# Which tables are gathered in the first and last steps of an embedding tower on one core: table 1 in the first step, four instead of five in the last

## The chip, the cores and the metric

The kernel runs on one core of a Trainium2 chip. The metric is the device time of one execution in microseconds; several executions are timed, and the median stands. A profile of one further execution shows what each engine did: TensorE (PE), VectorE (DVE), ScalarE (ACT), GpSimd (POOL) and the queue of SyncE (SP), which here only issues transfers.

## The reference

For each of 2048 samples, one row of 128 numbers is looked up in each of 26 tables. Together with the sample's own row (`r_bottom_output`) these are 27 features. All 351 products of two different features go, with the sample's own row, into a small network of three layers.

```python
e = jnp.stack([tbl_0[ids[:, 0]], tbl_1[ids[:, 1]], ..., tbl_25[ids[:, 25]]], axis=1)
all_emb = jnp.concatenate([bottom_output[:, None, :], embeddings], axis=1)
gram = jnp.einsum('bfd,bgd->bfg', all_emb, all_emb)
z = gram[:, _TRIU_I, _TRIU_J]
h = jnp.concatenate([z, r_bottom_output], axis=1)
h = jnp.maximum(h @ W_top1 + b_top1, 0.0)
h = jnp.maximum(h @ W_top2 + b_top2, 0.0)
y = h @ W_top3
```

All numbers are 32-bit floats. Nine of the tables are small (1000 or 1250 rows); the others have up to 125000.

## The kernel before

The 2048 samples are 16 tiles of 128. A step takes a pair of tiles (slot 0 and slot 1), so there are eight steps, 0 to 7. TensorE runs a loop over the steps; what differs in the first or last step is chosen by a branch. The other engines have all steps written out.

**Two ways to look up a row.** The 17 large tables are gathered: POOL issues one indirect transfer for 128 rows of one table (line 285), and TensorE transposes them in groups of up to four tables (`transpose_group`, entries T of the list `RING`; five groups for each slot). The nine small tables, numbered 0 to 8 in the list `OH`, are kept in SBUF and read by matmul: VectorE compares the ids with the row numbers and so makes a one-hot tile (`make_onehot`, line 547), and TensorE multiplies the table by it (`read_table`, line 313; entries A). "Table 1" is number 1 of this list. Tables 0 to 4 have 1250 rows, ten blocks of 125; tables 5 to 8 have 1000 rows, eight blocks. Matmuls take a rounded type here, so a table is kept as two halves, `table_hi` (rounded) and `table_lo` (what the rounding left), and one reading is two matmuls a block: 20 or 16. There are two one-hot buffers; table m uses buffer m mod 2, so it may be written only when TensorE has read the table that used this buffer before.

**Loading the tables, in step 0.** SP loads the nine tables one after another into four staging buffers (`load_table`, line 219), each load after the first four waiting until the table four places earlier is done with its buffer. ScalarE rounds a table into `table_hi` and copies that to PSUM (`round_table`, lines 477 and 483); VectorE subtracts it from the staged table into `table_lo` (`split_lo`, line 560). The scratch space in PSUM is one for all tables, so rounding and splitting of successive tables take turns. ScalarE rounds tables 0 and 1 first and then table m + 2 after it has copied out table m (`table_out`). VectorE goes table by table: one-hot tile, then split. The weights of the network are loaded after the last table (lines 235 to 240), and VectorE waits for them (`s_w`) before the one-hot tile of table 1 for step 1.

**The ring.** Results of readings and transposes go to three PSUM banks in the order of `RING`, and ScalarE copies each out into `embT` (`copy_out`, line 455). Within a step the order on TensorE is: tables 0, 1 and 2 with the rest of the previous pair's network between them, then group, table, group, table (groups 0 to 4 of slot 0 with tables 3 to 7), table 8, groups 0 and 1 of slot 1, the gram of slot 0 (line 358), and the remaining groups with the network of slot 0.

**Late tables.** In the last step some small tables are gathered rather than read: `late_tables(step)` says which. Before the change it is none in step 0 (`FIRST_LATE` is 0) and tables 4 to 8 in step 7 (`LAST_LATE` is 5). Their rows are gathered by POOL during steps 1 to 5, one table each step (`gather_late`, line 271), into a staging buffer that is free by then, and TensorE transposes them (`transpose_late`, line 322).

```python
FIRST_LATE, LAST_LATE = 0, 5
...
    return range(NOH - {0: FIRST_LATE, STEPS - 1: LAST_LATE}.get(step, 0), NOH)
```

## Time and profile before

| | before |
|---|---|
| median of 3 runs | 376.85 us (376.81 to 378.16) |
| the profiled execution | 375.47 us, its span 373.6 us |
| TensorE matmuls busy | 338.6 us, 91% of the span |
| VectorE busy | 222.4 us, 60% |
| ScalarE busy | 155.5 us, 42% |
| GpSimd busy | 267.0 us, 71% |
| longest shares of the chain that ended last | PE 80%, DVE 8%, ACT 5% |

Step 0 runs from the start to about 67 us, steps 1 to 6 take 43.7 us each, and the last one runs from 329 us to the end. The span goes from the first to the last instruction; the time of the execution holds also what lies around it. A row of a timeline gives start, duration, engine, line, operation, tiles and, in brackets, how long the engine was idle just before and who released it. Matmuls overlap, so their starts tell their pace, and their durations do not add up.

### The profile page before, as it was taken

Reading aid. Unit: us, or ns where it says so; the run is one execution under the profiler, and the core shown is the slowest. Engines: PE = TensorE matmul, PEld = TensorE weight load, DVE = VectorE, ACT = ScalarE, POOL = GpSimd, SP = SyncE. Lnnn points to the kernel's source line nnn. Section 1 sums busy time; section 2 is a strip of 40 time slices with the busy share of each in tenths; the row PEclk is TensorE's granted clock in tenths of the full one; section 3 lists DMA queues with packets and bytes.
Section 4 is the critical chain, followed back from the end, with each engine's and each line's share of the span. In section 5 each row is a group of like instructions: output and inputs, shape, how many; then the busy total and the mean of one; then the engine's idle time right before and its main releaser. Section 6 shows DMA issues by size and latency. Waiting matters only on the chain.

```text
span 373.6 us, 14146 instructions
## 1 busy us (share of the span) xinstructions
PE 338.6 (91%) x6295; PEld 315.1 (84%) x6295; DVE 222.4 (60%) x182; ACT 155.5 (42%) x305; POOL 267.0 (71%) x288
## 2 busy tenths in 40 slices
PE   0667768999999999999999999999999999999996
PEld 0657658999889988899889998899888998899695
DVE  3899760769446875469547694467753695561121
ACT  3588622334423444234342444234542343424632
POOL 6777777777777777777777777777777777777700
PEclk9999978999999999999999999999999999999999
DMA  6999932233222442234321342224422321212200
GB/s 176 262 240 260 312 106 73 57 99 102 74 73 59 108 106 60 73 84 99 91 77 51 100 104 77 70 57 112 98 64 76 85 54 51 59 53 58 55 7 3
DMA packets 24295, 35.73 MB, mean 96 GB/s; under 512 B 6628, under 2 KB 18164, under 8 KB 24280
## 3 DMA queue, kind: packets, MB, share of 16 engines
q0 software_dynamic: 9024, 18.50, 19.7%
q1 hardware_dynamic: 15256, 17.05, 17.5%
q8 instruction: 7, 0.11, 0.1%
q14 instruction: 8, 0.07, 0.1%
HBM read 35.52 MB, written 0.01 MB: 95 GB/s over the span
## 4 chain that ended last, share of the span: by engine, by line
PE 80%; DVE 8%; ACT 5%; issue 5%; DMA 1%; SPq 0%; DVEq 0%
PE ring L313 34%; PE gram_ps L358 14%; PE mlp_ps L374 12%; PE mlp_ps L403 8%; DVE onehot L547 6%; PE ring L347 6%; PE mlp_ps L370 4%; ACT embT L455 3%; PE ring L366 2%; DMA staged<-tbl 1%; DVE table_lo L560 1%; ACT table_hi L477 1%; ACT gram_ps L483 1%; ACT embT L472 1%; ACT mlp_ps L483 0%
## 5 line engine op out<-in xcount | busy, mean ns | idle before, releaser
L285 POOL DMA_INDIRECT emb<-tbl,ids_sb x272 | 256.9, 944 | 84.0 <-issue 76.8
L547 DVE TENSOR_TENSOR onehot<-oh_ids_sb,row_ids_ps 125x2560 fp32r<-125x2560 int32 (+1 forms) x67 | 173.3, 2596 | 37.1 <-PE ring L313 33.2
L313 PE MATMUL ring<-onehot,table_hi 125*128 125x256 f32 x614 | 158.5, 296 | 21.3 <-DVE table_lo L560 19.6
L313 PE MATMUL ring<-onehot,table_lo 125*128 125x256 f32 x614 | 151.7, 285 | 0.0
L455 ACT COPY embT<-ring 128x256 f32<-128x256 f32 (+2 forms) x152 | 92.6, 675 | 126.0 <-PE ring L313 96.8
L313 PEld LDWEIGHTS ring<-onehot,table_hi 125*128 125x128 f32 x614 | 118.8, 193 | 25.6 <-issue 18.7
L313 PEld LDWEIGHTS ring<-onehot,table_lo 125*128 125x128 f32 x614 | 119.1, 194 | 0.2
L573 DVE STREAM_TRANSPOSE gramT<-gram_ps 128x448 f32<-128x448 f32 x16 | 10.4, 650 | 93.3 <-PE gram_ps L358 93.3
L358 PE MATMUL gram_ps<-embT 128*27 128x27 f32 x4096 | 53.5, 194 | 8.1 <-issue 2.6
L358 PEld LDWEIGHTS gram_ps<-embT 128*27 128x27 f32 x4096 | 44.7, 104 | 18.0 <-issue 15.8
L374 PE MATMUL mlp_ps<-pairsT,w1z_sb 117*128 117x128 f32 x384 | 51.3, 277 | 0.0
L374 PEld LDWEIGHTS mlp_ps<-pairsT,w1z_sb 117*128 117x128 f32 x384 | 47.3, 194 | 0.1
L347 PE MATMUL ring<-ident,emb 128*128 128x128 f32 x272 | 43.1, 279 | 0.2
L468 ACT ACTIVATE h_sb<-mlp_ps,b_sb 128x128 f32<-128x128 f32 x64 | 23.5, 367 | 29.5 <-PE mlp_ps L374 29.5
L347 PEld LDWEIGHTS ring<-ident,emb 128*128 128x128 f32 x272 | 32.0, 143 | 1.3 <-ACT embT L455 0.9
L403 PE MATMUL mlp_ps<-w_sb,h_sb 128*128 128x256 f32 x128 | 31.1, 386 | 0.0
L403 PEld LDWEIGHTS mlp_ps<-w_sb,h_sb 128*128 128x128 f32 x128 | 23.0, 190 | 2.8
L370 PE MATMUL mlp_ps<-botT,w1b_sb 128*128 128x128 f32 x128 | 23.5, 287 | 0.0
L462 ACT COPY pairs<-gramT 128x182 f32<-128x182 f32 x16 | 5.6, 350 | 35.6 <-DVE gramT L573 35.6
L370 PEld LDWEIGHTS mlp_ps<-botT,w1b_sb 128*128 128x128 f32 x128 | 18.5, 195 | 0.2
L477 ACT CAST table_hi<-staged 125x1280 fp32r<-125x1280 f32 (+1 forms) x9 | 10.6, 1183 | 7.7 <-DMA staged<-tbl 7.7
L560 DVE TENSOR_TENSOR table_lo<-staged,gram_ps 125x1024 fp32r<-125x1024 f32 x9 | 10.9, 1215 | 3.1 <-ACT mlp_ps L483 3.1
(31 smaller groups left out, 95.8 us busy)
## 6 DMA issues: line engine op xcount, KB each, us to landing
oh_ids_sb<-oh_ids SPq DMA_DIRECT2D x67, 128.0 KB, 2.9
emb<-tbl,ids_sb POOLq DMA_INDIRECT x272, 2.6
staged<-tbl SPq DMA_DIRECT2D x5, 560.0 KB
staged<-tbl SPq DMA_DIRECT2D x4, 448.0 KB
botT<-bottom SPq DMA_DIRECT2D x16, 64.0 KB, 2.1
w1z_sb<-w_pairs SPq DMA_DIRECT2D x1, 702.0 KB
w_sb<-w SPq DMA_DIRECT2D x1, 512.0 KB
staged<-tbl SPq DMA_DIRECT2D x5, 65.0 KB
```

Source lines behind the costliest of these rows:

```text
L285: pool.indirect_dma_start(out=emb[:, slot, row, :], out_offset=None, in_=tables[row], in_offset=bass.IndirectOffsetOnAxis(ap=ids_sb[:, ste ...
L313: last = pe.matmul(out, part[:, OH_AT[m] + b, :], onehot[m % 2][:, b, :], start=(b == 0 and part is table_hi), stop=(b == n - 1 and part i ...
L347: last = pe.transpose(ring[bank_of(entry)][:, i, :], emb[:, slot, row, :], ident[:, :])
L358: last = pe.matmul(gram_ps[s * QUAD:s * QUAD + N_FEAT, q, 0:N_FEAT], e, e, start=True, stop=True)
L370: pe.matmul(mlp_ps[n % 2][:, 0:P], w1b_sb[:, n * P:(n + 1) * P], botT[:, slot, :], start=True, stop=False)
L374: last = pe.matmul(mlp_ps[n % 2][:, 0:P], w1z_sb[:, k, n * P:(n + 1) * P], pairsT[:, k, :], start=False, stop=(k == KT - 1))
L403: last = pe.matmul(mlp_ps[0][:, 0:H2], h1_sb[:, k, :], w2_sb[:, k, :], start=(k == 0), stop=(k == NT1 - 1))
L455: nc.scalar.copy(out, src).then_inc(s_free, 1)
L468: nc.scalar.activation(h1_sb[:, n, :], mlp_ps[n % 2][:, 0:P], ACT.Relu, bias=b1_sb[:, n:n + 1]).then_inc(s_h1, 1)
L477: nc.scalar.copy(table_hi[:, OH_AT[m]:OH_AT[m] + n, :], staged[m % STAGES][0:ROWS_PER_BLOCK, 0:n, :]).then_inc(s_hi, 1)
L547: made_it = nc.vector.tensor_tensor(out=onehot[m % 2][:, 0:n, :], in0=oh_ids_sb[0:ROWS_PER_BLOCK, m, :].unsqueeze(1).to_broadcast([ROWS_PE ...
L560: last = nc.vector.tensor_tensor(out=table_lo[:, OH_AT[m] + a:OH_AT[m] + b, :].rearrange("p n d -> p (n d)"), in0=staged[m % STAGES][0:ROW ...
```

## The change

In step 0, table 1 is not read by matmul: POOL gathers its rows ahead of all other rows, into a tile of its own (`late_first`), and TensorE transposes them after it has read table 0. Table 1 itself is loaded, rounded and split last of the nine (`LOAD_ORDER` is 0, 2 to 8, 1); its low half is one subtraction from SBUF, without the copy in PSUM. In the last step tables 5 to 8 are gathered (before: 4 to 8), so table 4 is read by matmul there. The ids of all nine small tables are now loaded for the gathers.

```diff
-FIRST_LATE, LAST_LATE = 0, 5
-LAST_GATHERED = max(FIRST_LATE, LAST_LATE)
+FIRST_LATE, LAST_LATE = range(1, 2), 4
+LAST_GATHERED = len(OH)
+LOAD_ORDER = [m for m in range(len(OH)) if m not in FIRST_LATE] + [*FIRST_LATE]
...
-    return range(NOH - {0: FIRST_LATE, STEPS - 1: LAST_LATE}.get(step, 0), NOH)
+    return {0: FIRST_LATE, STEPS - 1: range(NOH - LAST_LATE, NOH)}.get(step, range(0))
...
+    if entry == ("A", 2):
+        return ENTRIES * step + 1 + FREE_FROM
...
+        late_first = sb("late_first", [P, len(FIRST_LATE) * PAIR, D])
+        late_last = staged[STAGES - 1]
...
-            for m in range(NOH):
+            for place, m in enumerate(LOAD_ORDER):
                 if m not in late_tables(0):
                     load_oh_ids(0, m)
-                if m >= STAGES:
-                    sp.wait_ge(s_hi, m - STAGES + 1)
-                    sp.wait_ge(s_oh, made(0, m - STAGES))
+                if place >= STAGES:
+                    sp.wait_ge(s_hi, place - STAGES + 1)
+                    sp.wait_ge(s_oh, made(0, LOAD_ORDER[place - STAGES]))
...
             pool.wait_ge(s_ids, 16)
+            for m in late_tables(0):
+                gather_late(0, m)
             for step in range(STEPS):
...
-                        pool.wait_ge(s_oh, made(0, NOH - 1))
+                        pool.wait_ge(s_late_split, len(FIRST_LATE))
                     gather_late(STEPS - 1, late[step - 1])
...
                 read_table(step, 0)
+                with pe.If(step == 0):
+                    for m in late_tables(0):
+                        transpose_late(step, 0, m)
                 with pe.If(step != 0):
                     transpose_pairs(step - 1, 1)
-                read_table(step, 1)
-                with pe.If(step != 0):
+                    read_table(step, 1)
                     h1_begin(step - 1, 1)
                     h1_end(step - 1, 1)
                 read_table(step, 2)
...
-                if step == 0 and m + 2 < NOH:
-                    round_table(m + 2)
+                if step == 0 and len(FIRST_LATE) <= m < NOH - 2 + len(FIRST_LATE):
+                    round_table(LOAD_ORDER[m + 2 - len(FIRST_LATE)])
...
-            round_table(0)
-            round_table(1)
+            round_table(LOAD_ORDER[0])
+            round_table(LOAD_ORDER[1])
...
-                if m >= 2:
-                    dve.wait_ge(s_fill, filled(step, ("A", m - 2)))
+                used = [k for k in range(m % 2, m, 2) if k not in late_tables(step)]
+                if step == 0 and used or m >= 2 and step > 0:
+                    dve.wait_ge(s_fill, filled(step, ("A", used[-1])))
...
+                if m in late_tables(0):
+                    n = OH_BLOCKS[m]
+                    dve.wait_ge(s_hi, place + 1)
+                    nc.vector.tensor_tensor(out=table_lo[:, OH_AT[m]:OH_AT[m] + n, :], in0=staged[stage][0:ROWS_PER_BLOCK, 0:n, :],
+                                            in1=table_hi[:, OH_AT[m]:OH_AT[m] + n, :].bitcast(fp32),
+                                            op=ALU.subtract).then_inc(s_late_split, 1)
+                    return
```

VectorE in step 0, from the one-hot tile of table 0 on (`onehot0` and `onehot1` are the two buffers; `ring_filled` counts the readings and transposes that TensorE has finished; the number in `one_hot_ids_loaded` is the table's). Before:

```order
L547 TENSOR_TENSOR onehot0<-oh_ids_sb,row_ids_ps 125x2560 [waits one_hot_ids_loaded_0,row_ids_in_psum]
L560 TENSOR_TENSOR table_lo<-staged0,gram_ps 125x1024 [waits table_hi_in_psum,table_staged_0]
L560 TENSOR_TENSOR table_lo<-staged0,mlp_ps0 125x256
L547 TENSOR_TENSOR onehot1<-oh_ids_sb,row_ids_ps 125x2560 [waits one_hot_ids_loaded_1]
L560 TENSOR_TENSOR table_lo<-staged1,gram_ps 125x1024 [waits table_hi_in_psum,table_staged_1]
L560 TENSOR_TENSOR table_lo<-staged1,mlp_ps0 125x256
L547 TENSOR_TENSOR onehot0<-oh_ids_sb,row_ids_ps 125x2560 [waits ring_filled,one_hot_ids_loaded_2]
L560 TENSOR_TENSOR table_lo<-staged2,gram_ps 125x1024 [waits table_hi_in_psum,table_staged_2]
```

The same place of the changed kernel:

```order
L564 TENSOR_TENSOR onehot0<-oh_ids_sb,row_ids_ps 125x2560 [waits one_hot_ids_loaded_0,row_ids_in_psum]
L585 TENSOR_TENSOR table_lo<-staged0,gram_ps 125x1024 [waits table_hi_in_psum,table_staged_0]
L585 TENSOR_TENSOR table_lo<-staged0,mlp_ps0 125x256
L564 TENSOR_TENSOR onehot0<-oh_ids_sb,row_ids_ps 125x2560 [waits ring_filled,one_hot_ids_loaded_2]
L585 TENSOR_TENSOR table_lo<-staged1,gram_ps 125x1024 [waits table_hi_in_psum,table_staged_1]
L585 TENSOR_TENSOR table_lo<-staged1,mlp_ps0 125x256
L564 TENSOR_TENSOR onehot1<-oh_ids_sb,row_ids_ps 125x2560 [waits one_hot_ids_loaded_3]
L585 TENSOR_TENSOR table_lo<-staged2,gram_ps 125x1024 [waits table_hi_in_psum,table_staged_2]
```

The one-hot tile and the split of table 1 are gone from here; the tile of table 2 still goes into buffer 0 and still waits for TensorE, and that of table 3 no longer does.

SP's queue in step 0, the end of the table loads and the weights (`tbl_21`, `tbl_25` and `tbl_2` are tables 7, 8 and 1 of the list). Before:

```order
L219 DMA staged3<-tbl_21 112x1024 [waits onehot_ready,table_hi_ready]
L219 DMA staged3<-tbl_21 13x1024
L206 DMA oh_ids_sb<-oh_ids 128x256
L219 DMA staged0<-tbl_25 112x1024 [waits onehot_ready,table_hi_ready]
L219 DMA staged0<-tbl_25 13x1024
L235 DMA w1z_sb<-w1_pairs 117x3x512
L236 DMA w1b_sb<-w1_bottom 128x512
```

The changed kernel:

```order
L236 DMA staged3<-tbl_25 112x1024 [waits onehot_ready,table_hi_ready]
L236 DMA staged3<-tbl_25 13x1024
L236 DMA staged0<-tbl_2 112x1280 [waits onehot_ready,table_hi_ready]
L236 DMA staged0<-tbl_2 13x1280
L252 DMA w1z_sb<-w1_pairs 117x3x512
L253 DMA w1b_sb<-w1_bottom 128x512
```

Tables 2 to 8 have moved up by one place, and the load of table 1 with its wait now stands right ahead of the weights.

TensorE in the loop body, the end of table 4 (in bank `ring1`) and the start of the next group of gathered rows (in `ring2`). Before:

```order
L313 MATMUL ring1<-onehot0,table_hi 128x256
L313 MATMUL ring1<-onehot0,table_lo 128x256
L328 UNCONDITIONAL_BRANCH
L338 COMPARE_AND_BRANCH
L302 REGISTER_ALU [waits late_gathered_4]
L322 MATMUL ring1<-ident,staged3 128x128 [waits ring_copied_out]
L322 MATMUL ring1<-ident,staged3 128x128
L338 UNCONDITIONAL_BRANCH
L302 REGISTER_ALU [waits gathered_0_2]
L347 MATMUL ring2<-ident,emb 128x128 [waits ring_copied_out]
```

The changed kernel:

```order
L329 MATMUL ring1<-onehot0,table_hi 128x256
L329 MATMUL ring1<-onehot0,table_lo 128x256
L318 REGISTER_ALU [waits gathered_0_2]
L357 MATMUL ring2<-ident,emb 128x128 [waits ring_copied_out]
L357 MATMUL ring2<-ident,emb 128x128 x3
```

The branch to the transposes of a gathered table 4 is gone, so table 4 is read by its 20 matmuls in every step.

## Rows read from the trace of the kernel before

**Rows 1.** Stretches (us, busy by engine, granted clock, DMA share, GB/s): a middle step
```profile
67.20:110.90 43.70, 42.63 (x799) 40.12 (x797) 27.62 (x22) 16.86 (x36) 33.03 (x36) 1.00 0.32 83
```

**Rows 2.** Timeline of DVE in the first step
```profile
16.91 2.82 DVE L547 TENSOR_TENSOR onehot<-oh_ids_sb,row_ids_ps 125x2560 fp32r<-125x2560 int32 x1 [0.68 <-PE ring L313]
20.03 1.22 DVE L560 TENSOR_TENSOR table_lo<-staged,gram_ps 125x1024 fp32r<-125x1024 f32 x1 [0.30 <-ACT mlp_ps L483]
...
21.50 2.81 DVE L547 TENSOR_TENSOR onehot<-oh_ids_sb,row_ids_ps 125x2560 fp32r<-125x2560 int32 x1
...
25.69 2.81 DVE L547 TENSOR_TENSOR onehot<-oh_ids_sb,row_ids_ps 125x2560 fp32r<-125x2560 int32 x1
28.42 1.21 DVE L560 TENSOR_TENSOR table_lo<-staged,gram_ps 125x1024 fp32r<-125x1024 f32 x1
...
32.08 1.21 DVE L560 TENSOR_TENSOR table_lo<-staged,gram_ps 125x1024 fp32r<-125x1024 f32 x1
...
47.24 2.82 DVE L547 TENSOR_TENSOR onehot<-oh_ids_sb,row_ids_ps 125x2560 fp32r<-125x2560 int32 x1 [2.15 <-DMA b_sb<-b]
52.48 0.65 DVE L573 STREAM_TRANSPOSE gramT<-gram_ps 128x448 f32<-128x448 f32 x1 [2.42 <-PE gram_ps L358]
```

**Rows 3.** Timeline of PE in the first step
```profile
12.17 0.58 PE L313 MATMUL ring<-onehot,table_hi 125*128 125x256 f32 x1 [12.17 <-DVE table_lo L560]
...
16.60 0.41 PE L313 MATMUL ring<-onehot,table_hi 125*128 125x256 f32 x1
...
21.71 0.38 PE L313 MATMUL ring<-onehot,table_hi 125*128 125x256 f32 x1 [2.29 <-DVE table_lo L560]
...
51.62 0.68 PE L358 MATMUL gram_ps<-embT 128*27 128x27 f32 x38 [1.87 <-issue]
```

**Rows 4.** Timeline of ACT in the first step
```profile
17.27 1.31 ACT L477 CAST table_hi<-staged 125x1280 fp32r<-125x1280 f32 x1
...
24.41 0.63 ACT L455 COPY embT<-ring 128x256 f32<-128x256 f32 x1 [0.33 <-PE ring L313]
...
27.47 0.37 ACT L483 COPY mlp_ps<-table_hi 125x256 f32<-125x256 f32 x1
...
42.31 0.64 ACT L455 COPY embT<-ring 128x256 f32<-128x256 f32 x1 [0.43 <-PE ring L313]
```

**Rows 5.** Timeline of PE in step 6 and the last step
```profile
300.07 0.38 PE L313 MATMUL ring<-onehot,table_hi 125*128 125x256 f32 x1
...
302.55 0.60 PE L347 MATMUL ring<-ident,emb 128*128 128x128 f32 x4
...
343.83 0.38 PE L322 MATMUL ring<-ident,staged 128*128 128x128 f32 x2
344.27 0.66 PE L347 MATMUL ring<-ident,emb 128*128 128x128 f32 x4
...
348.78 3.77 PE L358 MATMUL gram_ps<-embT 128*27 128x27 f32 x256
```

**Rows 6.** Chain that ended last, in the last step: start, us, what
```profile
343.60 4.94 ACT embT L455 x10
```

**Rows 7.** Timeline of SP's queue in the first step
```profile
30.04 0.76 SPq L219 DMA_DIRECT2D staged<-tbl  x2
```

**Rows 8.** Two stretches of the first step, columns as in rows 1
```profile
35.00:46.00 11.00, 8.06 (x65) 7.40 (x64) 9.70 (x8) 7.80 (x12) 8.26 (x10) 1.00 1.04 296
...
52.30:57.00 4.70, 3.27 (x14) 2.87 (x15) 4.18 (x4) 1.99 (x5) 3.48 (x5) 0.50 0.22 60
```

**Rows 9.** Timeline of POOL in the first step
```profile
32.97 0.94 POOL L285 DMA_INDIRECT emb<-tbl,ids_sb  x1 [0.30 <-issue]
```

**Rows 10.** Transfers of 0 to 60 us: the gathers, with median us to landing
```profile
emb<-tbl,ids_sb POOLq DMA_INDIRECT x46, 7.9
```

**Rows 11.** By tile: duration ns min/median/max, first and last start, forms
```profile
L583 DVE SCALAR_TENSOR_TENSOR h_sb<-h_sb,w_sb x16: 424/425/426, 68.0 to 370.7; 128x256 f32<-128x256 f32 x16
...
L285 POOL DMA_INDIRECT emb<-tbl,ids_sb x272: 940/944/1100, 2.8 to 353.8; - x136
```

More of the change, by code:

```diff
@@ L158, in dlrm_tower @@
         s_emb = [[sem(f"gathered_{s}_{j}") for j in range(GROUPS)] for s in range(PAIR)]
[L159 removed]
+        s_late = {m: sem(f"late_gathered_{m}") for step in (0, STEPS - 1) for m in late_tables(step)}
         s_hi = sem("table_hi_ready")
@@ L288, in _ @@
                             ).then_inc(s_emb[slot][j], 16)
-                    if step == 0 and slot == 0:
-                        for m in late_tables(0):
-                            gather_late(0, m)
                 late = late_tables(STEPS - 1)
@@ L602, in _ @@
                 if step > 0:
-                    for m in range(2, late_tables(step).start):
-                        make_onehot(step, m)
+                    for m in range(2, NOH):
+                        if m not in late_tables(step):
+                            make_onehot(step, m)
                 if step + 1 < STEPS:
```

76 lines of the change are left out of this document (40 added, 36 removed).

## The prediction, made before the changed kernel had run

> **What bounds the kernel now.** I read three views in this order: the stretches by engine, the timelines of PE, DVE and ACT over the first step, and PE with the chain of waits over the last step. In a middle step TensorE is busy 42.63 of 43.70 us at a granted clock of 1.00, and the six steps between the first and the last are alike [rows 1]. So there only matmuls that leave TensorE count, and the change takes none from these steps. The two ends have other limits. In the first step TensorE waits for VectorE: table 2's first matmul stands idle 2.29 us for the low half of its table [rows 3]. VectorE in turn makes one one-hot tile and one low half per table, and from 21.50 on nothing stops it: the one-hot tiles of tables 3 and 4 start 4.19 us apart (21.50, 25.69) [rows 2]. In the last step the five gathered tables are so short on TensorE that ScalarE's copies out of the ring set the pace: ten copies in 4.94 us, then the gram [rows 5, 6].
>
> **First step: what it gains.** Table 1 leaves the loop of tables. One would expect a whole table's turn on VectorE, 4.19 us, to leave the path. It does not. The buffer of a one-hot tile goes by the parity of the table. Table 2 shares a buffer with table 0, not with table 1, so its one-hot tile must wait until TensorE has read table 0, before as after. It starts at 16.91, released by TensorE [rows 2]. Table 0's reading starts at 12.17 and the next table's first matmul is at 16.60 [rows 3]; it depends on table 0's load, rounding and split alone, which stay where they are. The one-hot tile and split of table 1 lay in the shadow of this reading: VectorE was idle only 0.68 before 16.91 [rows 2], and will now be idle there instead.
>
> What does go is ScalarE's lateness behind it. Table 2's rounding now takes table 1's place, ahead of table 0's copy-out. Before, it began at 17.27 [rows 4], and VectorE waited 0.30 for it before the split at 20.03. A split can start 2.73 after the start of its one-hot tile (25.69 to 28.42), so table 2's starts at 16.91 + 2.73 = 19.64 instead of 20.03: **0.39 us earlier**, and the seven tables' turns after it all shift by that, since VectorE was never idle in them [rows 2]. Bounds: 0.30 (the stated wait) and 0.39 if all else keeps up; what could take it away stands under the rivals. TensorE's 20 matmuls for table 1 were in the same gap and gain nothing; two transposes stand there now.
>
> Around it, edits that cost nothing and their cover. The two new gathers stand ahead of 34 others on POOL, where one takes 0.94 us and 0.30 between [rows 9], so all rows of the first step come 2.5 us later. The tightest is slot 1, group 1: its last gather, issued at 32.97 before, goes at 35.47, and with 7.9 us to landing in this stretch is there at 43.4 [rows 9, 10]. TensorE reaches it after table 8, whose 16 matmuls follow the reading of table 7, copied out at 42.31 [rows 4]: at 16/20 of 2.48 [rows 5], not before 42.31 + 2.0 - 0.39 = 43.9. If the cover were gone, up to 2.5 us would show. Their total stays 282 (34 in each of 8 steps and ten late ones), and after step 5 POOL is where it was. The transposes of table 1 wait for rows issued before 5.4: 5.4 + 7.9 = 13.3, ahead of 16.8. Behind that wait stands table 2's reading, which waits longer anyway.
>
> **The loads.** Table 1 is loaded last and its load waits for the split of table 5 where the last load waited for that of table 4. The old one was issued at 30.04 [rows 7]; table 5's split starts at 32.08 and takes 1.21 [rows 2], so less 0.39 the new one goes at 32.9, and the weights behind it on SP 2.86 us later. VectorE waits for the last of the weights, until 47.24, with the one-hot tile for step 1's table 1 and the first gram transposes queued behind [rows 2]. I take no cost: between 35 and 46 the DMA engines are full (share 1.04) [rows 8], so the landing follows the bytes ahead, which hardly change (table 1's ids for the first step, 128 KB, are not loaded, its rows add as much). The other end is 0.8, under the rivals.
>
> Table 1's rounding follows table 7's copy-out on ScalarE, at 42.31 + 0.64 - 0.39 = 42.6, 9.7 us after the issue of its load [rows 4]. Behind it is table 8's copy-out, due not before 43.9; its casting (1.31 us for a ten-block table) [rows 4] fits if the load has landed by then. VectorE's single split of table 1 reads both inputs from SBUF, which no table's split did. By its elements it takes 1.21 x 1280/1024 = 1.5 us; by the nearest row with two SBUF inputs, 0.42 for 256 elements [rows 11], at most 2.1. I take 1.5. It stands where VectorE was idle 2.15 us before 47.24 [rows 2], so 0 either way; without this cover there are 2.42 us of idle before 52.48.
>
> The gathers keep 940 to 1100 ns each while such two-input instructions run 16 times beside them [rows 11]. [...]
>
> **Last step: what it costs.** Table 4 is read by 20 matmuls again instead of two transposes. In the step before, its first matmul is at 300.07 and the next group's transposes start at 302.55: 2.48 us. In the last step the two transposes start at 343.83 and the next group at 344.27: 0.44 [rows 5]. TensorE comes 2.04 us later to that group. ScalarE gives part back: the copies from table 3's to the gram are ten in 4.94 us, 0.49 each [rows 6]. Before, that group's copy was fourth in line: 343.60 + 3 x 0.49 = 345.07. Now table 4 ends at 343.83 + 2.48 = 346.31, two copies have been made meanwhile, and the group's copy follows table 4's at 346.31 + 0.49 = 346.80. That is 1.73 later, and the rest is as before, so the gram moves from 348.78 [rows 5] to 350.5: **1.7 us lost**. Bounds: 2.04 - 2 x 0.49 = 1.06 if ScalarE gives back a whole pair, 2.04 if nothing. The extra one-hot tile (2.81) is made while table 3 is read, as in the other steps.
>
> **Sum.** -0.39 + 1.7 = +1.3 us. The profiled execution took 375.47 (span 373.6), so 376.8 for it; it was 1.38 under the median of the three runs, 376.85, and I add the difference to that: **378.2**. That is +0.35%, inside the 0.5% (1.9 us) that a measurement here can tell from no change.
>
> **Rivals.** (a) *TensorE's clock falls in the first step* (slower). After table 0, TensorE now waits from about 17.3 to 21.3, 4.0 us. [...] Table 2 would then take 4.43 (12.17 to 16.60) instead of 2.48 us, 1.95 more [rows 3, 5]. Its copy-out, at 24.41 before, is followed by table 4's rounding, done at 27.84: 3.43 [rows 4]. New: 24.02 + 3.43 = 27.45, due at 28.42 - 0.39 = 28.03 [rows 2]. So 0.58 is free, and from there it decides: with all of table 2 slow, 1.95 - 0.58 = 1.4 lost, 379.5 in all. [...]
>
> (b) *Late loads* (slower). If the weights land by their issue, at 47.24 + 2.86 = 50.1, VectorE's next one-hot tile ends at 52.92, and the gram transposes, due at 52.48 - 0.39, start 0.8 late: 379.0. A late table 1 would hold table 8's copy-out by about as much. Against it: the full DMA engines.
>
> (c) *The whole table leaves the path* (faster). -4.19 + 1.7 = -2.5: 374.4. It needs table 2's one-hot tile not to wait for table 0's reading. The wait is in the order of the instructions; for it speaks only that I may misread what table 0 waits for.
>
> (d) *The last step loses less*, with ScalarE giving back a whole pair and more: +0.3 to +0.7, 377.4.
>
> **Chances.** Forecast 0.53, (a) 0.19, (b) 0.12, (c) 0.07, (d) 0.09. Half of (a) and (b) and a tenth of the forecast end over 1.9 us slower, with some spread of the runs (376.81 to 378.16) on top: slower 0.30, same 0.63, faster 0.07. The range leaves out (c) and the far end of (a): 376.5 to 379.6.
>
> **What would show it.** Right: table 2's one-hot tile starts at 16.9, released by TensorE; VectorE idles over 4 us before it; the later tables' one-hot tiles start 0.3 to 0.4 earlier than before; the last step's stretch from table 4 to the gram is 1.7 longer. Wrong: table 2's 20 matmuls take over 4 us (a); a wait for weights past 49 or ScalarE idle before table 1's cast (b); one-hot 2 near 12 (c).

## The result and the profile of the changed kernel

The changed kernel takes **379.44 us** (median of 21 runs, 376.82 to 382.5); the kernel before, on the same chip, 376.67 (21 runs, 375.38 to 378.16). The ratio is 1.0070, with a 95% interval of 1.0053 to 1.0087: slower by 2.8 us. That is inside the range of the prediction, 1.2 us above its 378.2, and it is the slower case, which had 0.30.

The profiled execution took 380.94 us (span 379.1), one of the longer ones of the changed kernel, while that of the kernel before (375.47, span 373.6) was one of the shorter. So the two traces are 5.5 us apart where the medians are 2.8 apart, and a ledger of the two traces says where time can go, not how much goes in the median run. For one experiment below, the filled wait, no ratio is given: five of its six runs took 398 to 417 us at a mean granted clock of 0.95 to 0.96, as no run of another kernel here did, and whether the filling or the chip brought that on was not tried; its trace is of the sixth, of 382.11 us.

The ledger divides each trace at the first matmul of a step, at the start of table 8's one-hot tile in step 0 and at the start of the last step's first gram (all in us):

| stretch | before | after | difference |
|---|---|---|---|
| to table 8's one-hot tile, step 0 | 39.89 | 40.68 | +0.8 |
| from there to the start of step 1 | 27.20 | 29.51 | +2.3 |
| steps 1 to 6 | 262.15 | 264.53 | +2.4 |
| last step to its first gram | 19.54 | 21.38 | +1.8 |
| first gram to the end | 24.82 | 23.00 | -1.8 |

**The first step.** VectorE's timeline of the changed kernel, beside [rows 2] (start, duration, engine, line, instruction, count, idle before it and who ended it):

```profile
16.91 2.82 DVE L564 TENSOR_TENSOR onehot<-oh_ids_sb,row_ids_ps 125x2560 fp32r<-125x2560 int32 x1 [4.19 <-PE ring L329]
...
21.11 2.81 DVE L564 TENSOR_TENSOR onehot<-oh_ids_sb,row_ids_ps 125x2560 fp32r<-125x2560 int32 x1
...
26.06 2.82 DVE L564 TENSOR_TENSOR onehot<-oh_ids_sb,row_ids_ps 125x2560 fp32r<-125x2560 int32 x1 [0.68 <-PE ring L329]
```

Table 2's one-hot tile starts at 16.91, released by TensorE, after 4.19 us of idle; the next one starts at 21.11 instead of 21.50, the 0.39 of the forecast. But the one after that waits 0.68 for TensorE, which no tile there did before. TensorE's timeline and the stretches (columns as in [rows 1]) show why:

```profile
12.85 0.57 PE L329 MATMUL ring<-onehot,table_hi 125*128 125x256 f32 x1 [12.85 <-DVE table_lo L585]
...
16.64 0.38 PE L338 MATMUL ring<-ident,late_first 128*128 128x128 f32 x2
21.32 0.58 PE L329 MATMUL ring<-onehot,table_hi 125*128 125x256 f32 x1 [4.30 <-DVE table_lo L585]
...
25.75 0.74 PE L357 MATMUL ring<-ident,emb 128*128 128x128 f32 x4
```

```profile
16.50:21.50 5.00, 0.70 (x6) 0.47 (x5) 4.59 (x4) 2.40 (x4) 3.77 (x4) 0.77 1.06 261
21.50:25.00 3.50, 3.50 (x17) 3.50 (x18) 3.50 (x3) 1.47 (x3) 2.72 (x3) 0.50 1.02 265
...
66.90:70.20 3.30, 3.30 (x25) 2.63 (x12) 1.40 (x3) 0.69 (x2) 2.55 (x3) 0.51 0.24 65
```

TensorE stands idle for 4.30 us and comes back at a granted clock of 0.50. Table 2's 20 matmuls take 4.43 us (21.32 to 25.75). This is rival (a). From table 2's one-hot tile to table 8's the changed kernel needs 40.68 - 16.91 = 23.77 us, the kernel before 39.89 - 16.91 = 22.98.

**The rest of step 0.** Both grams have a gap with no releaser in the trace, as before. The first is shorter (1.25; in [rows 3] 1.87), the second longer (1.75; the kernel before 0.68), and behind the second the clock is down again (0.51 over 66.90 to 70.20 above). First the changed kernel, then the second gram of the kernel before:

```profile
47.31 3.31 PE L368 MATMUL gram_ps<-embT 128*27 128x27 f32 x220
51.88 0.51 PE L368 MATMUL gram_ps<-embT 128*27 128x27 f32 x36 [1.25 <-issue]
...
61.83 2.47 PE L368 MATMUL gram_ps<-embT 128*27 128x27 f32 x161
66.05 0.99 PE L368 MATMUL gram_ps<-embT 128*27 128x27 f32 x95 [1.75 <-issue]
66.97 3.67 PE L413 MATMUL mlp_ps<-w_sb,h_sb 128*128 128x256 f32 x8
```

```profile
61.15 2.68 PE L358 MATMUL gram_ps<-embT 128*27 128x27 f32 x159
64.51 1.01 PE L358 MATMUL gram_ps<-embT 128*27 128x27 f32 x97 [0.68 <-issue]
65.45 1.99 PE L403 MATMUL mlp_ps<-w_sb,h_sb 128*128 128x256 f32 x8
```

The eight matmuls behind the second gram last until step 1 starts: 1.64 us at a granted clock of 1.00 before (65.45 to 67.09), 3.22 us at 0.50 now (66.97 to 70.19). So of the 2.3 us that this stretch of the ledger has grown by, 1.6 are the clock behind the gap and 0.45 are the gaps themselves.

**The last step.** The chain of waits and TensorE's timeline, beside [rows 5, 6]:

```profile
349.50 2.44 PE ring L329 x20
351.94 0.02 issue
351.96 3.90 ACT embT L467 x8
355.86 0.24 ACT embT L484
356.10 0.01 issue
356.10 2.33 PE gram_ps L368 x144
```

```profile
355.60 0.94 POOL L304 DMA_INDIRECT emb<-tbl,ids_sb  x1 [0.30 <-issue]
```

From the start of the step to the gram it is 1.84 us longer, where the forecast had 1.7: after table 4's reading, eight copies in 3.90 us lead to the gram, where ten copies in 4.94 us led to it before. But the gram then takes 2.33 us, not 3.77 as in [rows 5]. The last row is POOL's last gather: it starts at 355.60, so the gram (from 356.10) runs when the gathers have all but ended. The whole last step is 44.38 us long, before 44.36.

### The profile page after: what moved, and what is told of

It reads as the page before. It is cut to its first block, busy times and chain, and to the rows that moved or that the text cites. A ratio compares the mean times of both kernels' runs of the same rounds, so it can differ in the third digit from the quotient of the medians.

```text
span 379.1 us, 14119 instructions
## 1 busy us (share of the span) xinstructions
PE 340.8 (90%) x6295; PEld 317.7 (84%) x6295; DVE 222.5 (59%) x181; ACT 153.8 (41%) x303; POOL 268.8 (71%) x288
## 2 busy tenths in 40 slices
DMA packets 24296, 35.77 MB, mean 94 GB/s; under 512 B 6629, under 2 KB 18165, under 8 KB 24281
## 4 chain that ended last, share of the span: by engine, by line
PE 79%; DVE 9%; issue 5%; ACT 5%; DMA 2%; SPq 0%; DVEq 0%
PE ring L329 34%; PE gram_ps L368 14%; PE mlp_ps L384 12%; PE mlp_ps L413 7%; DVE onehot L564 7%; PE ring L357 5%; PE mlp_ps L380 4%; ACT embT L467 2%; PE ring L376 2%; DMA staged<-tbl 2%; DVE table_lo L585 1%; ACT table_hi L489 1%; ACT gram_ps L498 1%; ACT embT L484 1%; DVE gramT L598 0%
## 5 line engine op out<-in xcount | busy, mean ns | idle before, releaser
L368 PE MATMUL gram_ps<-embT 128*27 128x27 f32 x4096 | 52.7, 194 | 8.2 <-issue 3.0
L384 PE MATMUL mlp_ps<-pairsT,w1z_sb 117*128 117x128 f32 x384 | 52.2, 280 | 0.0
L384 PEld LDWEIGHTS mlp_ps<-pairsT,w1z_sb 117*128 117x128 f32 x384 | 48.2, 197 | 0.1
L413 PE MATMUL mlp_ps<-w_sb,h_sb 128*128 128x256 f32 x128 | 32.8, 401 | 0.0
L413 PEld LDWEIGHTS mlp_ps<-w_sb,h_sb 128*128 128x128 f32 x128 | 24.1, 199 | 3.2
L606 DVE TENSOR_TENSOR h_sb<-mlp_ps,b_sb 128x256 f32<-128x256 f32 x16 | 6.7, 419 | 11.7 <-PE mlp_ps L413 11.5
```

The source lines that it names most:

```text
L368: last = pe.matmul(gram_ps[s * QUAD:s * QUAD + N_FEAT, q, 0:N_FEAT], e, e, start=True, stop=True)
L384: last = pe.matmul(mlp_ps[n % 2][:, 0:P], w1z_sb[:, k, n * P:(n + 1) * P], pairsT[:, k, :], start=False, stop=(k == KT - 1))
L413: last = pe.matmul(mlp_ps[0][:, 0:H2], h1_sb[:, k, :], w2_sb[:, k, :], start=(k == 0), stop=(k == NT1 - 1))
```

## The experiments

Medians and ratios are against the kernel before on the same chip in the same session. Each kernel has one trace.

**1. The two parts apart.**

```
# the first step's part alone (changed kernel)
-FIRST_LATE, LAST_LATE = range(1, 2), 4
+FIRST_LATE, LAST_LATE = range(1, 2), 5
# the last step's part alone (kernel before)
-FIRST_LATE, LAST_LATE = 0, 5
+FIRST_LATE, LAST_LATE = 0, 4
```

> The first step's part alone: table 1 gathered in the first step and loaded last, five tables gathered in the last step as before. Theory: the first step gains 0.4 us by order, and loses 0 to 1.4 where TensorE's clock falls in its longer wait ahead of table 2; the last step costs nothing here. So the changed kernel's 379.4 less 1.7: about 377.7, one us slower than before, with the wide spread of the changed kernel. Rival (all of the loss lies in the last step): 376.3, as before less 0.4, with the narrow spread of before.

> The last step's part alone: the kernel before, with four tables gathered in the last step and table 4 read there. Theory: 1.7 us slower than before, 378.4, with the spread of before (the first step is untouched), and the last step's stretch from table 4 to the gram 1.7 longer. Rival (the last step costs more in most executions than the profile shows): 2.5 or more slower, 379.2.

Measured: the first part alone 380.86 us, ratio 1.0116 (1.0086 to 1.0146); the last part alone 379.23, ratio 1.0062 (1.0025 to 1.0098). Both were expected to cost less, 377.7 and 378.4; the 379.2 of the second one's rival came, but its trace does not bear out the reason, a longer last step. Each alone costs about as much as both together or more, so the two are no sum. The trace of the last part alone is the surprise. Its last step is 44.46 us long, hardly more than before, while step 0, where not one matmul differs from the kernel before, ends at 70.22 instead of 67.09. The gaps in its two grams are 2.13 and 2.04 us (before: 1.87 and 0.68). What differs there is the length of TensorE's program. That led to experiments 4 and 5.

**2. The clock in the wait for table 2.** The wait is filled with 32 transposes of the identity, in step 0 alone.

```
                     for m in late_tables(0):
                         transpose_late(step, 0, m)
+                    for _ in range(32):
+                        pe.transpose(mlp_ps[1][:, 0:P], ident[:, :], ident[:, :])
```

> The changed kernel with 32 transposes of the identity into a bank that nothing reads then, put into TensorE's wait between the transposes of table 1 and table 2. Theory (a fallen clock in that wait costs time): table 2's 20 matmuls take 2.5 us instead of 4.4 to 4.7, the first step ends 1 to 1.4 us earlier where the clock fell: 378.2 in the median, and less spread. Rival (the clock there costs nothing, since VectorE sets the pace): 379.4 as the changed kernel, with its spread.

TensorE and VectorE in its trace:

```profile
16.85 3.66 PE L424 MATMUL mlp_ps<-ident 128*128 128x128 f32 x32
21.20 0.38 PE L330 MATMUL ring<-onehot,table_hi 125*128 125x256 f32 x1 [0.69 <-DVE table_lo L588]
```

```profile
16.79 2.82 DVE L567 TENSOR_TENSOR onehot<-oh_ids_sb,row_ids_ps 125x2560 fp32r<-125x2560 int32 x1 [4.87 <-PE ring L330]
...
29.37 2.28 DVE L567 TENSOR_TENSOR onehot<-oh_ids_sb,row_ids_ps 125x2048 fp32r<-125x2048 int32 x1
```

The granted clock stays at 1.00 from 16.5 to 24.0, table 2 takes 2.49 us, and VectorE has no idle between its one-hot tile and table 8's. From table 2's one-hot tile to table 8's (16.79 to 39.39) it needs 22.60 us: 0.38 less than the kernel before, the forecast's 0.39, and 1.17 less than the changed kernel. So the fall of the clock is worth 1.17 us at table 8; the rival had priced it at 1.4. What this saves in the whole is not shown: the traced execution took 382.11 us, 1.2 more than that of the changed kernel, so the expected 378.2 is not borne out. The gaps in its grams were longer, 4.10 us in all (experiment 5) where the changed kernel had 3.00.

**3. The other buffer for table 2.** Its one-hot tile takes table 1's buffer, so that it need not wait for table 0's reading.

```
+def onehot_of(m):
+    return m if m < 2 else (m + 1) % 2
-  onehot[m % 2][:, b, :]
+  onehot[onehot_of(m)][:, b, :]
```

> The changed kernel with the one-hot buffers given out another way (tables 0 and 1 as before, from table 2 on the other one of the two), so that table 2's one-hot tile does not share a buffer with table 0's and need not wait until TensorE has read table 0. Theory (that wait is why a whole table's turn does not leave the first step): the tile starts at 12.5 to 13 instead of 16.9, TensorE's long wait goes and with it the fallen clock; the first step ends 3 to 4 us earlier than that of the changed kernel: 375 to 376. Rival (loads and ScalarE pace the first step as much as VectorE): under 1 us gained, 378.5 or more.

The one-hot tile comes right behind table 0's split, and table 8's at 36.10 instead of 40.68:

```profile
11.90 2.81 DVE L568 TENSOR_TENSOR onehot<-oh_ids_sb,row_ids_ps 125x2560 fp32r<-125x2560 int32 x1
```

So it was the buffer that held table 2, as the prediction read it. But the time is 378.83, ratio 1.0071 (1.0040 to 1.0101), as the rival had it though not for its reason: the tables do come 4.6 us sooner, and that is gone by the end. Step 1 starts at 69.16, since the first gram alone has a gap of 3.59 us:

```profile
43.12 3.59 PE L372 MATMUL gram_ps<-embT 128*27 128x27 f32 x220
50.29 0.67 PE L372 MATMUL gram_ps<-embT 128*27 128x27 f32 x36 [3.59 <-issue]
```

**4. VectorE's code.** Steps 1, 2, 5 and 6 of the changed kernel take 44.50, 43.97, 44.76 and 43.93 us; all six took 43.64 to 43.73 before. In step 5 table 4's one-hot tile starts late, at 258.01, and right behind it a packet of an instruction queue is in the trace (transfers of 258 to 260 us: packets, MB, share):

```profile
q14 instruction: 1, 0.01, 1.0%
```

The changed kernel's page counts nine packets of the kind "instruction" on that queue, 0.07 MB, and seven on q8, 0.11 MB. Of its 24296 packets 15 are not under 8 KB: the seven of q8, some 16 KB each, and eight of q14, some 8 KB each (estimates from the two sums). Of those of q8 six move between 29 and 69 us, up to the end of TensorE's first pass (70.19), and one at 371. No row says which engine a packet of q14 serves. The author's guess was VectorE, held up at a tile that TensorE waits for; by this guess, moving VectorE's program by a few instructions frees steps 1 and 5.

```
-            nc.vector.memset(y_rows[:, :], 0.0).then_inc(s_h1, H1_FROM)
+            for k in range(6):
+                nc.vector.memset(y_rows[:, k:k + 1], 0.0)
+            nc.vector.memset(y_rows[:, 6:P], 0.0).then_inc(s_h1, H1_FROM)
```

> The changed kernel with the memset of y_rows cut into seven small ones, before the first table has landed: VectorE's program is six instructions longer at its start, and nothing else differs. [...] Six instructions more move the end of the piece back by two tiles: steps 1 and 5 take about 43.7 us instead of 44.50 and 44.76, steps 2 and 6 about 43.7 instead of 43.97 and 43.93, and the time falls by 1.5 to 2.4 us against the changed kernel's 379.4, to 377.0 to 378.0. Rival (clock): the long steps come from TensorE's clock alone or from the transfers: the steps stay at 44.5 and 44.8 and the time at 379 to 380.

VectorE in step 5, first of the changed kernel, then with the six instructions more:

```profile
248.89 5.55 DVE L564 TENSOR_TENSOR onehot<-oh_ids_sb,row_ids_ps 125x2560 fp32r<-125x2560 int32 x2 [1.38 <-PE ring L329]
258.01 5.02 DVE L564 TENSOR_TENSOR onehot<-oh_ids_sb,row_ids_ps 125x2560 fp32r<-125x2560 int32 x2 [3.57 <-PE ring L357]
```

```profile
249.00 5.55 DVE L564 TENSOR_TENSOR onehot<-oh_ids_sb,row_ids_ps 125x2560 fp32r<-125x2560 int32 x2 [1.39 <-PE ring L329]
257.75 5.13 DVE L564 TENSOR_TENSOR onehot<-oh_ids_sb,row_ids_ps 125x2560 fp32r<-125x2560 int32 x2 [3.20 <-PE ring L329]
```

The tile starts 0.37 us sooner after the one before it (8.75 instead of 9.12), and steps 5 and 6 take 43.72 and 43.67. Of the eight 8 KB packets of q14 in the span, two alone move by more than 2 us between the traces: those at 83.4 (step 1) and 259.2 (step 5) come at 55.8 and 238.0. So these two go with VectorE's program, the only thing that differs. The expected 377.0 to 378.0 took a piece of VectorE's code to end two tiles sooner; no run shows where such a piece ends, and what the traces show is these two packets, 27.6 and 21.2 us sooner. The tile makes 0.37 of the 1.04 us of step 5; the rest is in its two grams, 4.06 and 4.11 us in the changed kernel and 3.79 and 3.72 here, in which less of POOL's gathers falls (experiment 7).

This holds over all traces: in the five kernels with the first step's part and without these memsets step 5 takes 44.68 to 44.76 us, in the three with them 43.71 to 43.74. Steps 5 and 6 together give back 1.3 us. Step 1 did not: it took 44.75 in this trace. There too the tile of table 4 comes sooner (8.75 after the one before it instead of 9.15), but the step starts at a granted clock of 0.50 (69.90 to 71.30): table 0's 20 matmuls take 3.21 us, 2.59 in the kernel before. (In the two later kernels with the memsets the step took 43.96, but in one without them 43.98.) The time is 378.56, ratio 1.0046 (1.0019 to 1.0072); the expected 377.0 to 378.0 is missed, and the interval overlaps that of the changed kernel. So that the tile and the two packets move with VectorE's program is shown in the traces; its worth in the median is not.

**5. TensorE's code.** Three kernels that only move where TensorE's code lies, and one that moves what might be in its way. The first keeps, in the kernel with the last part alone, table 4's two transposes behind a condition that never holds. The second puts four transposes ahead of the loop of the kernel before. The third puts two into the wait of the changed kernel. The fourth loads a third of one weight and a quarter of another, and VectorE fills the rest with zeros.

```
# last part alone, code as long as before
+                last = STEPS - 1 if m in late_tables(STEPS - 1) else 99
# kernel before, moved
             pe.wait_ge(s_ident, 1)
+            for _ in range(4):
+                pe.transpose(mlp_ps[1][:, 0:P], ident[:, :], ident[:, :])
             with pe.Fori(0, STEPS) as step:
# changed kernel, moved back: as in experiment 2, but range(2)
# few weights (kernel before)
-  sp.dma_start(w1z_sb[:, :, :], ...)
+  sp.dma_start(w1z_sb[:, 0:1, :], ...)
-  sp.dma_start(w2_sb[:, :, :], ...)
+  sp.dma_start(w2_sb[:, 0:1, :], ...)
```

> The kernel with the last step's part alone (table 4 read from rows of its one-hot tile in the last step), and in TensorE's program, in addition, the code that the kernel before has for table 4's transposes, behind a condition that never holds. TensorE's code is thereby as long as before's from there on. Theory (code): the part of the last step costs nothing there (its transposes save what the gram gives back), and what that kernel lost, 2.5 us, it lost in step 0, where the pieces of TensorE's code end in other places of the first pass: with the old length the first step is as before's (step 1 starts at 67.1 instead of 70.2) and the time is 376 to 377. Rival (chance or data): the first step is as long as in the kernel with the last part alone, and the time stays at 378.5 to 379.5.

> The kernel before with four transposes of the identity in TensorE's program ahead of its loop, some 7 us before the first table is there; nothing else differs. The gaps in step 0's grams move from the 218th and 159th product to about the 214th and 155th. Theory (any other place costs): the gap in the second gram grows from 0.7 to about 2 us, step 1 starts 1.5 to 3 us later than 67.1, and the time is 377.8 to 379. Rival (only shorter code costs, or the place is nothing): step 1 starts at 67 and the time stays at 376 to 376.9.

> The changed kernel with two more transposes of the identity in TensorE's program, in the first step alone, in the wait ahead of table 2, into a PSUM tile that nothing reads then. They are for the length of the program: the idle gaps in step 0's two grams, which stand behind the 220th and 161st product there and behind the 218th and 159th in the kernel before, come back to the 218th and 159th. Theory (TensorE's code): with the ends of the pieces of code where the kernel before has them, the gap in the second gram is 0.7 to 1.0 us instead of 1.75, the clock stays up behind it, step 1 starts at about 68.5 instead of 70.2, and the time is 377.3 to 378.2 instead of 379.4. Rival (it is the changed first step itself): the gap moves but keeps its length, and the time stays at 379 to 380.

> The kernel before, which loads a third of the pair weights and a quarter of the second layer's and fills the rest with zeros, so its result is not the reference's. Theory (code behind transfers): the idle gaps in step 0's two grams (2.6 us in all in the kernel before, with no releaser in the trace) are TensorE waiting for its next piece of code, which queues behind the weights' transfers in the DMA engines: with some 0.8 MB less in flight the gaps are under 1.2 us in all, step 1 starts 1 to 3 us earlier than 67.1, and the time is 374 to 376. Rival: the gaps have nothing to do with the transfers: they stay at 2.5 us or more and the time within 0.5 us of 376.7.

Two of the gaps, in the second gram of step 0: the kernel before moved by four, then the changed kernel moved back:

```profile
61.85 2.16 PE L358 MATMUL gram_ps<-embT 128*27 128x27 f32 x155
65.70 1.04 PE L358 MATMUL gram_ps<-embT 128*27 128x27 f32 x101 [1.70 <-issue]
```

```profile
58.12 2.57 PE L368 MATMUL gram_ps<-embT 128*27 128x27 f32 x159
61.83 1.48 PE L368 MATMUL gram_ps<-embT 128*27 128x27 f32 x97 [1.14 <-issue]
```

The gap moves exactly with the code. In the first gram (256 records for its 128 products) it stands behind the 218th record in the kernel before, the 214th with four transposes more ahead of it, the 220th in the changed kernel and the 188th there with the 32 transposes of experiment 2; in the second gram always 59 lower. So it belongs to a place in TensorE's code, not to data. What speaks for code arriving is the other queue of the kind "instruction", q8, with its seven packets of some 16 KB. In each of the 14 traces, for both gaps, one of them lands 1.2 to 1.5 us before the gap ends. In the kernel before, one starts at 49.12 and lands at 50.18, and the first gap lasts from 49.75 to 51.62 (transfers of 49 to 50.3):

```profile
q8 instruction: 1, 0.02, 5.1%
```

In experiment 3 the packet starts 1.23 us after TensorE has stopped, and the gap is 3.59. So in these traces the end of a gap goes with the landing of this packet. The two gaps of a trace together, in us:

| the gaps stand behind records | sum of the two gaps |
|---|---|
| 218 and 159, as before (six kernels) | 2.55 before, 2.26 last part with long code, 2.41 few weights, 2.12 changed and moved back, 2.62 and 2.72 (experiments 6 and 8) |
| any other place (eight kernels) | at 220 and 161: 3.00 changed, 3.36, 5.12; elsewhere 4.10, 3.59, 4.17, 3.66, 3.87 |

The times say this less clearly. Last part with long code: 376.91, ratio 1.0008 (0.9981 to 1.0035), where it was 379.23 with the short code: as the theory expected, though the two intervals overlap a little. The kernel before moved by four: 377.61, ratio 1.0032 (1.0010 to 1.0053), so 1.2 us for nothing but the place, less than the expected 377.8 to 379; its trace starts step 1 at 69.72, 2.6 later, and gains 0.94 back in the last step (43.42). The changed kernel moved back: 380.01, ratio 1.0094 (1.0060 to 1.0127) in six runs, though its trace (376.59, its shortest execution) starts step 1 at 64.88: the theory expected 377.3 to 378.2 and missed, and the time is the rival's, whose reason the trace does not bear out. Few weights: 375.58, ratio 0.9991 (0.9969 to 1.0013). Its trace starts step 1 at 65.77, 1.3 sooner, as the theory had it, but its gaps are 2.41 in all where under 1.2 was expected, close to the 2.55 of the kernel before: they stay with 0.87 MB less to transfer (34.86 instead of 35.73). Why a packet comes later at one place than at another stays open.

**6. Both programs moved back, in the changed kernel**: the two transposes and the seven memsets together.

> The changed kernel with both: the two transposes in TensorE's program and the six more memsets in VectorE's. Theory (two pieces of code): step 0 as with the transposes alone, steps 1, 2, 5 and 6 at 43.7, so the time is what the order of the first step leaves: about 0.4 us gained, 1.3 us lost to the clock that falls in the wait for table 2, nothing in the last step; 376.5 to 377.6, within 0.3% of the kernel before. Rival (code places do not add up, or are chance): over 378.5.

378.62 us, ratio 1.0063 (1.0035 to 1.0090): the expected 376.5 to 377.6 is missed, by what the expectation put at nothing, the last step. The trace lets the ledger be made without the code: span 376.5, 2.9 over that of the kernel before. Step 1 starts 0.80 later (67.89), steps 1 to 6 take 262.41 us (+0.26; steps 2 to 6 are 43.65 to 43.74), the last step 46.20 (+1.84). Here is that last step, the gram and POOL's last gather:

```profile
351.68 3.78 PE L368 MATMUL gram_ps<-embT 128*27 128x27 f32 x256
...
355.54 0.60 PE L357 MATMUL ring<-ident,emb 128*128 128x128 f32 x4
```

```profile
354.90 0.94 POOL L304 DMA_INDIRECT emb<-tbl,ids_sb  x1 [0.30 <-issue]
```

TensorE is at the gram 4.4 us sooner than in the changed kernel, POOL is still gathering, the gram takes 3.78, and the 1.84 us of table 4's reading reach the end in full.

**7. Gathers and the gram.** The kernel before, with gathers in step 0 alone (and those for the last step).

```
-                        for row, _ in group_features(j):
+                        for row, _ in group_features(j) if step == 0 else []:
                             pool.indirect_dma_start(
-                pe.wait_ge(s_emb[slot][j], 16 * len(rows) * (step + 1))
+                pe.wait_ge(s_emb[slot][j], 16 * len(rows))
```

> The kernel before, in which POOL gathers rows in the first step alone (and the late rows of the last step): steps 1 to 7 transpose the rows of step 0 again, so the result of those steps is not the reference's. Theory (gathers slow the gram): the gram's 128 small products take 3.7 to 3.8 us while gathers run and 2.33 us when they have ended, as in the last step, so each gram of steps 1 to 7 but the last takes about 2.35 us, and the time falls by 12 to 19 us from 376.7, to 358 to 365. Rival (place in the program): the last gram is short since h2 and the following step's work are not behind it, not because the gathers have ended: the grams stay at 3.7 to 3.8 us and the time within 1 us of 376.7.

The grams of steps 1 and 6 in its trace (POOL's last gather is at 229):

```profile
94.17 2.33 PE L358 MATMUL gram_ps<-embT 128*27 128x27 f32 x256
103.28 3.16 PE L358 MATMUL gram_ps<-embT 128*27 128x27 f32 x256
...
300.20 2.33 PE L358 MATMUL gram_ps<-embT 128*27 128x27 f32 x256
309.31 2.34 PE L358 MATMUL gram_ps<-embT 128*27 128x27 f32 x256
```

358.37 us, ratio 0.9529 (0.9495 to 0.9563). A gram takes 2.33 us without gathers and 3.12 to 3.16 beside the few that are left for the last step, in steps 1 to 4. A step falls from 43.7 to 40.57 us, of which the two grams are 2.8 (3.78 and 3.70 before). The more of the gathers' time falls into a gram, the longer it is: 3.16 us with 1.9 us of it, 3.77 with 2.8 and 4.11 with 3.1 (a gram of this trace, one of the kernel before, one of the changed kernel). The rival, the gram's place in the program, falls.

**8. All that seemed to help**: table 2's other buffer and both programs moved back.

> The kernel in which table 2's one-hot tile takes the other buffer, so that it need not wait for table 0's reading, with both additions to the code: two transposes for TensorE, six memsets for VectorE. Theory: there the tables of the first step are read some 2.4 us sooner than in the kernel before (table 8's from 41.0 instead of 43.4), and what it lost were the code places: step 0's grams with 5.1 us of gaps instead of 2.6, steps 1, 2, 5 and 6 with 2.4 us in all. With these back, 373.8 to 375.0, faster than the kernel before by 0.3 to 0.7%. Rival (the gain of the first step is eaten by step 0's weights and code, whatever the place): the grams of step 0 wait as long as before, and the time is 376 to 377.5.

376.79 us, ratio 1.0006 (0.9985 to 1.0027): no faster than the kernel before. Its steps do start sooner, step 1 at 63.67 (before 67.09) and step 7 at 326.14 (329.24). Then the last step takes 50.76 us (its trace is of the longest of its 12 runs, 378.67). TensorE in it, and POOL's last two gathers:

```profile
352.01 0.66 PE L361 MATMUL ring<-ident,emb 128*128 128x128 f32 x4 [0.24 <-DMA emb<-tbl,ids_sb]
...
357.05 0.81 PE L361 MATMUL ring<-ident,emb 128*128 128x128 f32 x4 [2.32 <-DMA emb<-tbl,ids_sb]
```

```profile
354.49 0.95 POOL L308 DMA_INDIRECT emb<-tbl,ids_sb  x1 [0.30 <-issue]
355.75 0.94 POOL L308 DMA_INDIRECT emb<-tbl,ids_sb  x1 [0.30 <-issue]
```

It waits for rows, which the kernel before never does in its last step. POOL's 282 gathers follow each other with 0.30 between, from 2.73 to 355.75 (2.85 to 353.83 in the kernel before). Here the last of that group's four gathers starts at 354.49, and its rows are there 2.56 later. In the kernel before it starts at 352.59, which makes 355.15 (an estimate, with the same 2.56), and TensorE transposes the group at 355.38: some 0.2 us is all that it has in hand.

Of the 1.90 us between the two starts, 1.76 come from one gather that the change itself holds up: it starts at 40.36, beside VectorE's split of table 1, and takes 2.70 us instead of 0.94 (shown below for the changed kernel). Without that the wait of 2.32 would be some 0.6 (an estimate); this was not tried. Behind the wait the clock is lower, too: 357.05 to 362.90 ran at 0.71.

The few-weights kernel agrees: it began step 7 at 327.98, waited 0.99 us for those rows, and its last step took 45.52. So what TensorE gains in the first steps is lost at the end to POOL's stream in both. The expected rival had the right time for another reason.

## Why the prediction was right, and where it was not

*First step, -0.39: right.* The one-hot tile came at 16.91, released by TensorE, the next one 0.39 sooner, and table 8's 0.38 sooner after it where the clock was held up (experiment 2). That the first of them is at 16.91 again is luck: table 0's load landed later, so its reading starts at 12.85, not at 12.17, but its matmuls, from the second on, start 0.21 us apart up to 15.79 and 0.12 apart behind it (0.21 throughout before), and it takes 3.79 us instead of 4.43. In the five other traces in which the tile waits so, it starts at 16.20 to 17.32. Rival (c), the whole table's turn, needs another buffer, as experiment 3 shows.

*The clock: the step that failed.* The sign that the prediction named for rival (a), over 4 us for table 2's 20 matmuls, came: 4.43. The prediction gave rival (a) 0.19; before, TensorE had come back at full spacing after 2.29 us of idle (table 2's 20 matmuls in 2.5 us from 21.71) and at a granted clock of 0.50 after 1.87 [rows 3, 8]. It came back at 0.50 after 4.30. Over all traces, in the five with that longer wait unfilled (3.67 to 4.30 us) table 2's matmuls take 3.82 to 4.44 us; in the six with the old order (2.06 to 2.34 idle) they take 2.5 in three and 3.4 to 3.6 in three. So the one row of before that spoke against the fall, full spacing after 2.29, was one draw of two, and a wait nearly twice as long lost it each time. The price of 1.4 was 1.17.

The same happens behind the second gram of step 0, which no rival had: the stretch from there to step 1 ran at 1.00 in seven traces, with a gap of 0.68 to 1.71 us in the gram, and at 0.50 to 0.61 in the other seven, with 1.53 to 2.19.

The timed runs show the clock as well. Of the 21 of the changed kernel, the five with a mean granted clock of 0.995 or more took 376.8 to 377.8 us, the eleven at 0.982 to 0.986 took 378.6 to 380.3 and the five at 0.976 to 0.978 took 380.9 to 382.5. But the kernel before, at 0.995 or more in its runs beside the experiments, took 375.3 in the median, and the five here 377.7. So the changed kernel's spread goes with the clock, but the difference between the two kernels is there at a like clock too.

*The loads: right for the weights, wrong for the split.* The weights ended VectorE's wait at 48.13 instead of 47.24, not past 49 (rival (b); 49.17 in the first part alone). The split with two SBUF inputs took 1.43 us, as estimated, under cover on VectorE. But the prediction put it at nothing for POOL too, and there it costs. VectorE, then POOL in the changed kernel:

```profile
45.78 1.43 DVE L578 TENSOR_TENSOR table_lo<-staged,table_hi 125x1280 fp32r<-125x1280 f32 x1
```

```profile
45.40 2.62 POOL L304 DMA_INDIRECT emb<-tbl,ids_sb  x1 [0.30 <-issue]
```

In all eight traces with this split one gather beside it takes 1.54 to 2.70 us instead of 0.94 and ends 0.8 us after the split; in the six without it no gather but the very first takes over 1.04. The prediction had gone by rows of shorter instructions with two SBUF inputs (0.42 us each), beside which the gathers keep 940 to 1100 ns [rows 11]; the mean of all gathers, 950 ns (before 944), hides it. POOL never makes up for it: the last of 282 gathers starts at 354.40 to 355.75 in the seven traces with the split that have as many, and at 353.83 to 353.88 in the three without. In the changed kernel TensorE comes too late at the end to wait for those rows; in experiment 8 it waits.

*The last step, 1.7: right to the gram, wrong at the end.* It is 1.84 to the gram. The step that failed is that the gram's 1.7 was counted as 1.7 at the end: how long the gram takes depends on whether POOL has finished. With TensorE early (step 7 from 328.6 or 330.3, experiments 5 and 6) the last step takes 46.2 us, 1.8 more than the 44.36 of the kernel before at 329.24. With TensorE late (333.5 to 335.9, four kernels) it takes 44.4, because the gram runs behind the gathers. The two kernels with the last part alone issue two gathers fewer, which end sooner, and theirs takes 44.46 from 330.59 and from 332.94. With the old last step and TensorE late (332.98 and 336.34) it takes 43.4. So the part costs 1.8 us when TensorE is early and 1.0 when it is late, and each delay ahead of it is paid back by up to 1.8.

*The middle steps: wrong.* "The change takes none from these steps" left out that it might add to them. In the trace they are 2.4 us longer, and 1.3 of it (steps 5 and 6) goes when VectorE's program is six instructions longer (experiment 4).

*Step 0's grams: left out.* The gap of 1.87 us with no releaser stood in [rows 3], and I did not ask what it was. It stands at a place in TensorE's code, and a packet of some 16 KB on q8 lands 1.44 us before it ends (experiment 5). The change moved it, and its trace loses 2.3 us between table 8 and step 1. What of that the median run loses is not settled (experiment 5): the changed kernel with its code moved back is no faster in the median (380.01).

With both programs moved back, -0.38 + 1.17 from the first step and +1.84 from the last make +2.6, and that kernel measures +2.3 (378.62 against 376.28). The changed kernel's +2.8 has a different make-up, more delay and less at the end; that the two medians are alike is due to the payback. That the time lies in the forecast's range is luck in the same way: the trace's +5.5 is +0.8 where -0.39 was forecast, +4.7 in stretches put at nothing and nothing in the last step, where 1.7 was forecast. Rival (a) forecast 379.5, close to 379.44, and had none of these but the first.

## What to carry to other kernels

Before you count a gain on the busiest engine, look for a second stream that never pauses (here POOL's gathers) and work out how long before its end the busy engine comes: that margin is all you can gain, and here it was some 0.2 us. Ask of a change what it does to that stream as well: one VectorE instruction of 1.43 us made POOL's 0.6 to 1.8 us longer. Ask of every gap without a releaser in the first pass of a loop whether it moves with the length of the program: here four transposes ahead of the loop moved the gaps in step 0's grams by four records, to other instructions of a part that the edit doesn't touch. Cost a longer wait on TensorE at the lower clock for the work behind it, unless a row of like length says otherwise: here 3.67 to 4.30 us of idle brought 3.82 to 4.44 us for 20 matmuls that take 2.5 at a granted clock of 1.00.

## What the runs showed of the hardware that was not expected

A gram of 128 small products (27 columns each) takes 2.33 us alone and 3.6 to 4.1 us beside the full stream of indirect gathers on POOL, at a granted clock of 1.00 in both; the larger matmuls of the same steps show no such difference (20 matmuls of a table take 2.40 us of the chain with gathers and without). What the two share was not tried.

Four transposes ahead of the loop, with nothing else changed, moved the gaps in the first pass by four records and the time by 1.2 us. Seven packets, 0.11 MB, go over q8 in each trace, and 2.1 to 5.1 us of gaps end 1.2 to 1.5 us after two of them have landed.
